# Seven shared units ahead of the groups and nine behind them, and four blocks of the accumulators summed by TensorE instead of two

## The edit

Seven shared units stand ahead of the groups instead of eight, and nine behind them instead of eight. In front, TensorE's `out_T(0)` now comes before `shared_down(6)`. At the end, TensorE sums both accumulators for blocks 4 to 7, into four PSUM banks; VectorE keeps blocks 0 to 3. VectorE's `add_second` calls, which stood between the last shared units, now come after all of them. Stores go out in the order 0 to 7.

```diff
-    BEHIND = 22
+    BEHIND = 21
-    ROUTED, LATE = 4, 8
+    ROUTED, LATE = 4, 9
-    assert ... EARLY == 8
+    assert ... EARLY == 7
-    BY_PE = (4, 5)
-    finals = (0, 1, 2, 3, 6, 7, 4, 5)
+    BY_PE = (4, 5, 6, 7)
+    finals = tuple(range(NR))
 # ScalarE, ahead of the groups
             silu(('s', 6))
-            silu(('s', 7))
 # VectorE, ahead of the groups
-            shared_mul(7)
...
-            shared_add(7)
 # VectorE, behind the groups
+            sums = (X, A, AQ, AV)
             def add_sums(k):
...
-                dve.tensor_tensor(..., (X, A)[k][:, :]..., ALU.add).then_inc(fin_done, 1)
+                dve.tensor_tensor(..., sums[k][:, :]..., ALU.add).then_inc(fin_done, 1)
             finish(NG - 2)
-            for s in range(24, 27):
+            for s in range(23, 27):
...
             add_first(2)
             add_first(3)
             shared_add(28)
-            shared_mul(29)
-            add_first(6)
-            shared_add(29)
-            shared_mul(30)
-            add_second(0)
-            add_second(1)
-            shared_add(30)
-            shared_mul(31)
-            add_second(2)
-            add_second(3)
-            shared_add(31)
-            add_first(7)
-            add_second(6)
-            add_second(7)
-            add_sums(0)
-            add_sums(1)
+            for s in range(29, NT):
+                shared_mul(s)
+                shared_add(s)
+            for r in range(4):
+                add_second(r)
+            for k in range(len(BY_PE)):
+                add_sums(k)
 # TensorE, ahead of the groups
             keys_queries(0)
-            shared_up(7)
             shared_down(5)
             attention_out(0)
+            out_T(0)
             shared_down(6)
-            out_T(0)
             out_projection(0)
             first_rows(0)
-            shared_down(7)
 # TensorE, at the end
+            pe.wait_ge(q_done, q_at['project', B - 1] + 1)
+            pe.wait_ge(v_done, v_at['out T', B - 1] + 1)
             for i in range(2):
                 for k, r in enumerate(BY_PE):
                     pe.wait_ge(acc_in[i][RB * r // NA], 16)
-                    last = pe.matmul((X, A)[k][:, :], ident, acc_back(i, r)..., start=(i == 0), stop=(i == 1))
+                    last = pe.matmul(sums[k][:, :], ident, acc_back(i, r)..., start=(i == 0), stop=(i == 1))
```

More of the change, by code:

```diff
@@ L35, in block_kernel @@
     WARM = 18
-    ROUTED, LATE = 4, 8
+    ROUTED, LATE = 4, 9
     EARLY = NT - NG - LATE
-    assert NG == B and M * NT == P and P + REST == CAP and EARLY == 8
+    assert NG == B and M * NT == P and P + REST == CAP and EARLY == 7
     pieces = [(0, 8), (8, 16), (16, 24), (24, 28), (28, 32)]
@@ L1160, in add_sums @@
                 dve.wait_ge(y_done, down_at['s', RB * r + RB - 1] + 1)
-                dve.tensor_tensor(x_sb[:, tiles(r), :], x_sb[:, tiles(r), :], (X, A)[k][:, :].rearrange("p (n d) -> p n d", d=D), ALU.add).then_inc(fin_done, 1)
+                dve.tensor_tensor(x_sb[:, tiles(r), :], x_sb[:, tiles(r), :], sums[k][:, :].rearrange("p (n d) -> p n d", d=D), ALU.add).then_inc(fin_done, 1)
             finish(NG - 2)
-            for s in range(24, 27):
+            for s in range(23, 27):
                 shared_mul(s)
@@ L1526, in _ @@
                     pe.wait_ge(acc_in[i][RB * r // NA], 16)
-                    last = pe.matmul((X, A)[k][:, :], ident, acc_back(i, r).rearrange("p n d -> p (n d)"), start=(i == 0), stop=(i == 1))
+                    last = pe.matmul(sums[k][:, :], ident, acc_back(i, r).rearrange("p n d -> p (n d)"), start=(i == 0), stop=(i == 1))
                     if i == 1:
```

## The program it belongs to

```
xn  = layernorm(x)
out = x + attention(xn) + ffn(xn)

attention: two projections each for q, k, v; elu(q)+1, elu(k)+1; 16 heads of 8
           S = k^T q; out = v S / (q.k + eps); @ Wo + bo; y = xn + out; layernorm with gamma, beta
ffn:       shared_out = swiglu(xn, shared_w1, shared_w2)           # every token
           top 8 of 64 experts by softmax(xn @ wg.T), weights renormalised
           each expert takes up to 160 of its tokens: swiglu(rows, expert_w1, expert_w2) * weight
           combined[token] += row
           ffn = shared_out + combined
swiglu(x): x1, x2 = split(x @ w1.T); (x1 * silu(x2)) @ w2.T         # 384 wide inside
```

## The kernel as it stood

| what | us |
|---|---|
| median of 3 runs (lowest, highest) | 342.09 (341.94, 343.13) |
| the profiled execution's own time | 342.71 |
| its span in the trace | 340.9 |
| busy in the span: TensorE matmul / VectorE / ScalarE / GpSimd | 328.4 / 276.6 / 205.6 / 240.3 |
| shared up matmuls (L1268), 384 instructions | 48.3 |
| shared down matmuls (L1277), 192 instructions | 27.3 |
| last instruction of TensorE, of VectorE, end of span | 337.04, 337.76, 340.9 |

### One profiled run, no edit

One profiled execution on the slowest core, in us unless ns is written; L12 is line 12 of the kernel. 1 busy time (PEld: TensorE's weight loads), 2 busy tenths in 40 slices (PEclk: granted clock), 3 DMA queues, 4 the chain that ended last, 5 costly groups with the idle time before them and its releaser, 6 DMA issues.

```text
span 340.9 us, 9293 instructions
## 1 busy us (share of the span) xinstructions
PE 328.4 (96%) x3067; PEld 307.6 (90%) x3067; DVE 276.6 (81%) x1137; ACT 205.6 (60%) x449; POOL 240.3 (70%) x243
## 2 busy tenths in 40 slices
PE   8899789999999999999999999999999999999995
PEld 8898678889999999999999999999999999999992
DVE  3799897987878778797979798989878897846595
ACT  3789833556656595757475938474678565674320
POOL 5687723567878878877788778887787877876500
PEclk9999999999999999999999999999999999999999
DMA  7998533599887878787888787878888888863698
GB/s 221 348 383 318 148 84 122 216 301 285 191 212 183 232 165 231 164 229 188 219 193 214 183 210 183 211 184 204 195 196 210 187 215 186 207 133 33 138 361 265
DMA packets 60111, 71.16 MB, mean 209 GB/s; under 512 B 14880, under 2 KB 47904, under 8 KB 60064
## 3 DMA queue, kind: packets, MB, share of 16 engines
q1 hardware_dynamic: 42592, 56.40, 51.8%
q0 software_dynamic: 15360, 13.12, 25.7%
q10 hardware_dynamic: 2112, 1.05, 1.0%
HBM read 54.72 MB, written 15.43 MB: 206 GB/s over the span
## 4 chain that ended last, share of the span: by engine, by line
PE 74%; ACT 8%; DMA 6%; DVE 6%; issue 3%; POOL 1%; SPq 0%; POOLq 0%; DVEq 0%; ACTq 0%
PE bank L1335 27%; PE bank L1345 10%; PE bank L1268 7%; PE bank L1277 4%; PE bank L1380 3%; PE bank L1354 3%; DMA acc<-ys,idx_r 2%; DMA ew<-acc 2%; PE bank L1426 2%; PE bank L1386 2%; PE bank L1404 2%; PE bank L1420 2%; DMA gath<-xng,idx_g 2%; ACT L541 2%; PE bank L1309 2%
## 5 line engine op out<-in xcount | busy, mean ns | idle before, releaser
L507 POOL DMA_INDIRECT acc<-ys,idx_g x64 | 103.0, 1609 | 25.9 <-issue 13.8
L1335 PE MATMUL bank<-xe,ew 128*128 128x160 f32 x768 | 116.8, 302 | 0.6 <-ACT xe L596 0.4
L1335 PEld LDWEIGHTS bank<-xe,ew 128*128 128x128 f32 x768 | 107.3, 190 | 2.7 <-ACT xe L596 1.3
L488 POOL DMA_INDIRECT gath<-xng,idx_g x80 | 80.7, 1009 | 35.9 <-issue 20.7
L569 ACT ACTIVATE si<-bank 128x480 f32<-128x480 f32 (+1 forms) x96 | 52.0, 542 | 59.5 <-PE bank L1335 29.9
L773 DVE TENSOR_TENSOR ac<-si,bank 128x480 f32<-128x480 f32 x64 | 41.7, 651 | 17.2 <-ACT si L569 15.3
L1345 PE MATMUL bank<-ew,ac 128*128 128x128 f32 x384 | 53.4, 275 | 0.0
L1345 PEld LDWEIGHTS bank<-ew,ac 128*128 128x128 f32 x384 | 49.5, 192 | 1.0 <-issue 0.2
L1268 PE MATMUL bank<-xT,shw 128*128 128x128 f32 x384 | 48.3, 276 | 0.2 <-DVE acs L764 0.2
L1268 PEld LDWEIGHTS bank<-xT,shw 128*128 128x128 f32 x384 | 46.2, 194 | 0.4 <-issue 0.3
L602 ACT ACTIVATE ys<-bank,gath 128x128 f32<-128x128 f32 x64 | 23.5, 368 | 13.3 <-PE bank L1345 13.3
(11 more groups left out here) (162 smaller groups left out, 581.7 us busy)
## 6 DMA issues: line engine op xcount, KB each, us to landing
ew<-in_expert_w SPq DMA_DIRECT2D x64, 384.0 KB, 4.1
ew<-in_expert_w SPq DMA_DIRECT2D x64, 192.0 KB, 3.6
ew<-acc SPq DMA_DIRECT2D x8, 512.0 KB, 6.9
x_sb<-in_x SPq DMA_DIRECT2D x8, 256.0 KB, 6.3
xng<-xn SPq DMA_DIRECT2D x8, 256.0 KB, 4.8
acc<-zeros SPq DMA_DIRECT2D x4, 512.0 KB, 5.3
acc<-betas SPq DMA_DIRECT2D x4, 512.0 KB, 2.9
gath<-xng,idx_g POOLq DMA_INDIRECT x80, 4.0
```

What stands on the lines that cost most here:

```text
L488: pool.indirect_dma_start(out=gath[:, p, m, :], out_offset=None, in_=xng, in_offset=bass.IndirectOffsetOnAxis(ap=idx_g[:, g % 4, m:m + 1], ...
L507: pool.indirect_dma_start(out=acc[adds_to[g, m]], out_offset=bass.IndirectOffsetOnAxis(ap=idx, axis=0), in_=src, in_offset=None, compute_o ...
L1335: last = pe.matmul(h_view(n, half_ + 1, CAP)[:, c, :], ew[p][m][:, k * P:(k + 1) * P], xe[:, p, m, :], start=True, stop=True)
```

## Timing with the edit

Run time went up by 1.5%.

The changed kernel took 347.82 us (median of 10 runs, 347.38 to 349.35) against 342.65 us for the kernel before beside it (10 runs, 341.94 to 344.38). The ratio is 1.0154, 95% interval [1.0132, 1.0176]: 5.2 us slower. The profiled execution took 348.1 us, its span is 346.3 us, and its granted clock is 1.0. The forecast was 346.2 us with a range up to 347.0, so the direction was right and the size too small. The forecast started from the 342.09 us of three earlier runs of the kernel before; as an increase it was +4.1 us, and +5.2 us was measured.

What follows compares the result with a forecast made beforehand. TensorE was taken to set the pace where the change acts. The terms 2.01 + 3.45 - 0.95 - 0.4 gave +4.1 us, or 346.2 us, with a range of 344.9 to 347.0.

Steps and rivals of the forecast that it cites:

- sums of two more blocks: At the end, TensorE sums four blocks of both accumulators instead of two, sixteen instructions in 6.9 us: +3.45 us.
- one more unit behind the groups: Behind the groups, nine shared units stand instead of eight, one following another every 2.01 us: +2.01 us.
- TensorE's stall before the last down matmuls: Between last shared units, VectorE no longer waits for the second accumulator's loads, which held back the last product: -0.95 us.
- start of the first expert matmul: Ahead of the groups, the removed unit was mostly filler before the gathers; start earlier by 0.4 us, at most about 1.1.
- VectorE has slack there: At the end, VectorE's add per finished block takes 0.69 us, under TensorE's 0.86 us, so the last sum still decides.
- two hoped-for gains: VectorE's ended wait between the last shared units, -0.95 us, and the earlier turning of rows in front, -0.4 us.

## Looking back

### Why the prediction was right in direction and too low

The main cause of the slowdown is work put on TensorE where it alone sets the end. Behind the groups TensorE runs the last shared units back to back, then the accumulators' sums, and one add and one store hang on the last sum. Two things were added to that line. Each was undone alone. With TensorE summing two blocks instead of four, nine units still standing behind the groups, the kernel took 344.19 us against 347.82. With the units put back to eight and eight, four blocks still summed by TensorE, it took 345.45 us. The sums are the larger part.

The forecast took the kernel before at 342.09 us; beside the changed kernel it took 342.65 us. So some 0.6 us of the distance from 346.2 to 347.82 us lie in the base, and 1.1 us in the increase (+4.1 forecast, +5.2 measured). The difference of the two spans, 346.3 less 340.9 = 5.4 us, adds up from the traces:

| term | forecast | measured |
|---|---|---|
| sums of two more blocks (6.88 less 3.45) | +3.45 | +3.43 |
| one more unit behind the groups | +2.01 | +2.01 |
| TensorE's stall before the last down matmuls (0.84, was 0.95) | -0.95 | -0.11 |
| start of the first expert matmul (55.60, was 55.56) | -0.4 | +0.04 |
| drift through the groups | 0 | +0.48 |
| last add's end to the end of the span (2.69, was 3.14) | 0 | -0.45 |
| sum | +4.1 | +5.4 |

**The sums and the unit: right.** The step that VectorE has slack there, so that taking adds from it brings nothing, held as well. VectorE waited 1.60 us for the first of the four sums and 0.17 us for each of the others.

**The stall: wrong, and the largest miss (0.84 us).** The step that failed was that VectorE's wait for the second accumulator's loads, which held back the product that the last down matmuls read, was the whole reason for 0.95 us of idle TensorE. The wait was there, but it was worth 0.11 us. VectorE's rows and the down matmuls that they wait for, in the kernel before and then after:

```profile
330.65 1.29 DVE L1153 TENSOR_TENSOR x_sb<-x_sb,ew 128x512 f32<-128x512 f32 x2 [0.16 <-DMA ew<-acc]
330.88 0.83 PE L1277 MATMUL bank<-shw,acs 128*128 128x128 f32 x6
331.86 0.28 DVE L781 TENSOR_TENSOR x_sb<-x_sb,bank 128x128 f32<-128x128 f32 x1
332.06 0.55 DVE L764 TENSOR_TENSOR acs<-si,bank 128x384 f32<-128x384 f32 x1
```

```profile
333.40 0.83 PE L1267 MATMUL bank<-shw,acs 128*128 128x128 f32 x6
334.27 0.29 DVE L780 TENSOR_TENSOR x_sb<-x_sb,bank 128x128 f32<-128x128 f32 x1 [1.26 <-PE bank L1267]
334.48 0.55 DVE L763 TENSOR_TENSOR acs<-si,bank 128x384 f32<-128x384 f32 x1
```

On VectorE the last product stands behind the add of the unit before, and that add has to wait for that unit's down matmuls. After the last up matmuls TensorE has nothing to cover the two. In the kernel before, those down matmuls ended at 331.71 us (330.88 and 0.83) and the add began 0.15 us later, behind adds that had waited for a load; after the change it begins 0.04 us later. The difference is the 0.11 us. With the units as in the kernel before and the second accumulator's adds behind them all, the stall was 0.84 us. With those adds between the units, nine units behind the groups and no load left to wait for, it was 0.84 us too. With the last product put ahead of the add it fell to 0.47 us, and TensorE waited for the add instead. The row that the forecast read named the product as releaser; what the product itself had to wait for was guessed.

**The start of the groups: mechanism right, size wrong.** The forecast was that the unit in front only filled a wait and that 0.4 us would be won all the same. Nothing was won. TensorE came 0.7 us earlier to the turning of the gathered rows, then waited 0.52 us for the third gather and 0.64 us for ScalarE's copy, which began at 55.28 us, before at 55.23. In the kernel before, the down matmuls of the eighth unit stood in exactly the place of that last wait. With eight units in front the experts started at 55.55 to 55.56 us, with seven at 55.48 to 55.60 in the profiles whose clock had not fallen, and at 57.00 in the one where it had.

**The drift through the groups** was not forecast, and it isn't shown to belong to the change. From its first expert matmul to the turning of the last group's rows the changed kernel took 244.77 us in its profiled execution, the kernel before 244.29. Two other kernels with the same front and groups, which differ from the changed kernel only behind the groups, took 244.18 and 244.21 us, and the changed kernel with the eighth unit back in front took 244.56. So the 0.48 us lie within what such profiles differ by; what makes them differ is not shown.

**The last store** gave something back that was not forecast. In the kernel before, the stores were issued while the DMA engines still loaded accumulators, and took 2.8 to 3.1 us to land. With the end moved back the loads were done, and the stores took 2.2 to 2.3 us. With two blocks summed by TensorE and nine units behind the groups, so with the old order and spacing of the stores but the loads all but over, they took 2.3 to 2.4 us, which points to the loads as what had slowed them. Only this kept the miss from being larger. The range was too narrow because two hoped-for gains, together 1.35 us, were each entered at their likeliest value, with no room for both to fail.

### What to carry to other kernels

Before work is moved to the end of a program, read which engine runs there without a gap: whatever is given to it is paid in full, however much another engine is relieved. A unit of work ahead of a wait can be free and the same unit behind everything costs its whole duration, so "filler" should be moved only to a place with a wait of its own. When a stall is to be claimed as a gain, follow the releaser one step further, to what the releasing instruction stood behind in its own engine's list. After work has been taken away, read the granted clock again.

### What the runs showed of the hardware that was not expected

Taking filler out can slow TensorE down. With six shared units ahead of the groups instead of seven (one tile's shared FFN left out altogether) the kernel took 350.01 us instead of 347.82. Its granted clock was 0.70 on average from 50 to 52 us and stood at 0.50, that is 1.2 GHz instead of 2.4, from 52 to 60 us, through the start of group 0. Before the fall TensorE had been busy for 3.06 us of the 5 us from 45 to 50, where the changed kernel, whose clock stayed at 1.00, had 4.42. Twelve expert matmul instructions took 3.57 us there instead of 1.90. One execution was profiled, but the mean granted clock was 0.98 to 0.99 in all four runs. The three kernels with seven units in front had so low a clock in two of 22 runs (0.989 and 0.99) and 0.995 or more in the others. Two things stay open. The same execution had a first fall, from 40 to 45 us (0.66 on average), which a kernel with seven units in front also had in its profile (0.68), while the changed kernel had none. And the changed kernel was busy for only 3.35 us of the 5 us from 50 to 55 and kept its clock. The Trainium skill, page "TensorE: Matmul & The Clock Gate", section "What's actually happening", says that a hardware monitor sets the clock gate by how busy the array has been recently, with 1.2 and 2.4 GHz as the two states. This trace agrees on the two levels (0.50 and 1.00) and shows the fall behind a thinner stretch of work; how thin is too thin it does not show.
